# A two-layer graph network on one core: the edge weights and their high parts in 512-wide halves, the low parts of the stationary operands on VectorE, and the transposed adjacency loaded later at the head

## The chip, the core and the metric

The kernel runs on one core of a Trainium2 chip. The metric is device time in microseconds, the median over runs. TensorE multiplies, VectorE and ScalarE work elementwise and can read its results in PSUM, GpSimd works elementwise in SBUF, and SyncE issues the DMA transfers.

## The reference

For 8 graphs of 1024 nodes with 128 features, with the weighted adjacency matrix adj (1024 x 1024, float32):

```python
h = jnp.maximum(_layernorm(x, axis=-1), 0.0)
# entry layer: sum over neighbours, divided by the degree
degree = adjacency_matrix.sum(axis=-1)[:, :, None]
sum_neighbors = jnp.einsum('bid,bij->bjd', embeddings, cost_matrix) / degree
out = relu(jnp.einsum('bnk,dk->bnd', concatenate([embeddings, sum_neighbors]), W) + b)
x = x + out
h = jnp.maximum(_layernorm(x, axis=-1), 0.0)
# three convolutions, relu behind all but the last
h = h @ W + b
nh = h / jnp.maximum(norm, EPS)
ew = edge_weight * jnp.einsum('bij,bkj->bik', nh, nh)
h = jnp.einsum('bpq,bqc->bpc', ew, h)
# and x = x + h at the end
```

## The kernel before

**Phases and slots.** The work is 32 phases: for each graph g, phase (0, g) is the entry layer's sum over neighbours, and (1, g), (2, g), (3, g) are the three convolutions. `Plan.order` interleaves two graphs, so that the small steps of one are done under the large products of the other: (0,0), (0,1), (1,0), (1,1), (2,0), (2,1), (0,2), (3,0), (0,3), (3,1), (1,2) and so on. A phase has eight slots, q0 to q7, one for each block of 128 nodes. Slots number the whole program, and each engine walks through them in order.

**A slot.** In float32 precision each operand of a large product is split into a high part (rounded to the fast format F32R) and a low part (the rest), and three products are summed. For slot s of a convolution: TensorE forms the cosines of 128 against 1024 nodes in `gram`, a pair of PSUM buffers (L364, six matmuls of 512 columns, three slots ahead: COS_AHEAD); VectorE multiplies them by the inverse norm and adj_t into `ew` (L457, two slots ahead); ScalarE writes the high part `mov_hi` (L618, two ahead); GpSimd subtracts it from ew for the low part `mov_lo`, in halves (L736, one ahead); TensorE adds the products of mov_hi into `ysum` in `sum_high(s)` (L384, four matmuls) and those of mov_lo in `sum_low(s-1)`, one slot later (L393, two matmuls). In slot q7, sum_low(s) follows directly, since the phase ends there. In a sum phase the moving operand is adj itself: ScalarE makes mov_hi from it (L623), VectorE mov_lo (L466), and there are no cosines. The cosines of slot c wait until ew of slot c-2 has read their gram buffer.

**Around a phase.** When ysum is full, ScalarE copies both halves to `yt` (L668) once `item_done` has counted the last product; the first product of the next phase waits for it (y_read). Then follow, for a convolution, H (L407), val (L564), the transposes (L409), ht_hi and ht_lo (L686, L572), squares (L698), the inverse root (rec, pair, half, rnorm: L486 to L494) and the stationary operands sta_hi on ScalarE (L714) and `sta_lo` on GpSimd (L748). The plan puts each at a slot (`Plan.at`); sta_lo of a second convolution stands at slot q5 of the phase before. In the sum phases and at the head the layer norm (bn_stats, L474, to nbias, L499) and h_sb (L635) come in between.

**Loads.** adj and adj_t come in pairs of blocks of 1 MB (1024 KB; x is 512 KB a graph, the constants 640 KB). adj has three buffers: load k+3 waits until VectorE has made mov_lo of both blocks of load k. adj_t has a buffer for each of two graphs. SyncE issues all loads in the order of their due slots (the list `loads`).

## Time and profile before

| | |
|---|---|
| median of 3 timed runs | 856.03 us (854.97 to 862.48) |
| the profiled execution | 851.99 us |
| its span | 850.2 us |
| mean granted clock of TensorE | 0.978 of full speed |
| busy: TensorE, GpSimd, VectorE, ScalarE | 90%, 68%, 65%, 58% |

A busy TensorE is not TensorE at its best: a 512-wide matmul is listed with about 0.39 us, while the next one starts before it ends. Where the text speaks of TensorE's pace it takes the distance between starts.

### The profile page before, as it was taken

To read this page: it belongs to the slowest core of one execution; us is meant where nothing else is said; L and a number is where in the kernel's file an instruction comes from. 1 tells how busy PE (TensorE), PEld (TensorE's weight loads), DVE (VectorE), ACT (ScalarE), POOL (GpSimd) and SP (SyncE) were. 2 spreads that over 40 slices of the span, in tenths; PEclk is the share of its full clock that TensorE was granted. 3 is DMA by queue.
4 is the path that set the end of the run, shared out by engine and by line. 5 is a ranking of instruction groups with operands and counts; after the bars stand their busy time and mean duration, and the time that the engine had idled before them with its cause. 6 is when DMAs were issued, how large, how long until landed. Compare 5 with 4: busy or idle time off the path is not lost.

```text
span 850.2 us, 11329 instructions
## 1 busy us (share of the span) xinstructions
PE 763.0 (90%) x3712; PEld 624.9 (74%) x3712; DVE 550.2 (65%) x1092; ACT 489.8 (58%) x1081; POOL 575.1 (68%) x452
## 2 busy tenths in 40 slices
PE   4657889998899999998899999998899999999996
PEld 4546767786777777877677787776777787787775
DVE  5465556667777656565878765576777765665563
ACT  6445546575684565566667554457568456555462
POOL 1104479882747788895474879887174778889895
PEclk9889999999999999999999999999999999999999
DMA  9960200004443260001543450000454220000001
GB/s 353 410 232 1 74 1 2 1 1 149 166 156 100 99 222 2 1 1 53 205 142 121 150 195 28 1 1 1 148 186 138 100 100 25 1 1 2 1 0 50
DMA packets 34251, 76.89 MB, mean 90 GB/s; under 512 B 1296, under 2 KB 17680, under 8 KB 34192
## 3 DMA queue, kind: packets, MB, share of 16 engines
q1 hardware_dynamic: 34192, 76.16, 25.5%
q8 instruction: 30, 0.49, 0.2%
q14 instruction: 29, 0.24, 0.1%
HBM read 71.96 MB, written 4.19 MB: 90 GB/s over the span
## 4 chain that ended last, share of the span: by engine, by line
PE 44%; ACT 15%; POOL 15%; DVE 14%; issue 9%; DMA 2%; POOLq 0%; ACTq 0%; DVEq 0%
PE gram L364 16%; PE ysum L384 13%; POOL mov_lo L736 13%; PE stage L407 8%; PE ysum L393 6%; ACT squares L698 5%; DVE ew L457 5%; ACT mov_hi L618 3%; ACT val L635 3%; POOL sta_lo L748 3%; PE stage L409 2%; ACT ht_hi L686 2%; DVE pair L488 2%; DVE mov_lo L466 1%; DMA adj_sb<-in_adj 1%
## 5 line engine op out<-in xcount | busy, mean ns | idle before, releaser
L736 POOL TENSOR_TENSOR mov_lo<-ew,mov_hi 128x512 fp32r<-128x512 f32 x384 | 490.3, 1306 | 225.4 <-ACT mov_hi L618 212.1
L618 ACT ACTIVATE mov_hi<-ew 128x1024 fp32r<-128x1024 f32 x192 | 202.8, 1058 | 272.9 <-DVE ew L457 242.4
L457 DVE SCALAR_TENSOR_TENSOR ew<-gram,rnorm,adjt_sb 128x1024 f32<-128x1024 f32 x192 | 244.3, 1279 | 154.9 <-PE gram L364 138.6
L384 PE MATMUL ysum<-mov_hi,sta_hi 128*128 128x512 f32 x512 | 173.6, 410 | 25.6 <-ACT yt L668 13.0
L393 PE MATMUL ysum<-mov_lo,sta_hi 128*128 128x512 f32 x512 | 163.3, 399 | 24.3 <-POOL mov_lo L736 18.5
L384 PE MATMUL ysum<-mov_hi,sta_lo 128*128 128x512 f32 x512 | 164.8, 393 | 0.0
L393 PEld LDWEIGHTS ysum<-mov_lo,sta_hi 128*128 128x128 f32 x512 | 96.0, 188 | 58.1 <-POOL mov_lo L736 32.0
L384 PEld LDWEIGHTS ysum<-mov_hi,sta_hi 128*128 128x128 f32 x512 | 90.8, 190 | 47.8 <-issue 24.4
L364 PE MATMUL gram<-ht_hi,ht_lo 128*128 128x512 f32 x384 | 123.8, 394 | 1.5 <-DVE ew L457 1.5
L364 PE MATMUL gram<-ht_lo,ht_hi 128*128 128x512 f32 x384 | 123.8, 394 | 0.0
L364 PE MATMUL gram<-ht_hi 128*128 128x512 f32 x384 | 123.6, 393 | 0.0
L466 DVE TENSOR_TENSOR mov_lo<-adj_sb,mov_hi 128x1024 fp32r<-128x1024 f32 x64 | 83.0, 1316 | 48.8 <-ACT mov_hi L623 30.4
L384 PEld LDWEIGHTS ysum<-mov_hi,sta_lo 128*128 128x128 f32 x512 | 96.9, 189 | 19.5
L364 PEld LDWEIGHTS gram<-ht_lo,ht_hi 128*128 128x128 f32 x384 | 72.9, 190 | 15.8
L364 PEld LDWEIGHTS gram<-ht_hi,ht_lo 128*128 128x128 f32 x384 | 72.2, 188 | 16.7 <-DVE ew L457 2.0
L364 PEld LDWEIGHTS gram<-ht_hi 128*128 128x128 f32 x384 | 72.9, 190 | 15.7
L623 ACT ACTIVATE mov_hi<-adj_sb 128x1024 fp32r<-128x1024 f32 x64 | 67.4, 1053 | 25.0 <-DMA adj_sb<-in_adj 13.2
L748 POOL TENSOR_TENSOR sta_lo<-val,sta_hi 128x512 fp32r<-128x512 f32 x48 | 64.7, 1367 | 21.5 <-ACT sta_hi L714 21.5
L698 ACT ACTIVATE squares<-val 128x128 bf16<-128x128 f32 x192 | 56.8, 300 | 0.8
L407 PEld LDWEIGHTS stage<-cst,yt 128*128 128x128 f32 x384 | 50.8, 206 | 2.4
L409 PE MATMUL stage<-cst,val 128*128 128x128 f32 x256 | 36.5, 280 | 15.6 <-ACT val L635 15.0
L407 PE MATMUL stage<-cst,yt 128*128 128x128 f32 x384 | 50.4, 288 | 0.0
(43 smaller groups left out, 617.7 us busy)
## 6 DMA issues: line engine op xcount, KB each, us to landing
adj_sb<-in_adj SPq DMA_DIRECT2D x32, 1024.0 KB, 6.0
adjt_sb<-in_adj_t SPq DMA_DIRECT2D x32, 1024.0 KB, 5.1
x_sb<-in_x SPq DMA_DIRECT2D x8, 512.0 KB, 5.3
out<-x_sb SPq DMA_DIRECT2D x8, 512.0 KB, 3.2
cst<-in_consts SPq DMA_DIRECT2D x1, 640.0 KB, 4.9
```

The source lines that it names most:

```text
L364: mm = nc.tensor.matmul(gram[:, c % 2, part], sta[:, cols], mov[:, part], start=(sta is lo), stop=(sta is hi and mov is hi))
L384: mm = nc.tensor.matmul(ysum[:, part], sta[:, q * P:(q + 1) * P], mov_hi[:, s % RING_HI, part], start=(q == 0 and sta is hi), stop=False)
L393: mm = nc.tensor.matmul(ysum[:, part], sta_hi[p % 2][:, q * P:(q + 1) * P], mov_lo[:, s % RING_LO, part], start=False, stop=(q == NT - 1))
L407: mm = nc.tensor.matmul(stage[:, t, :], src[0], src[1], start=True, stop=True)
L409: mm = nc.tensor.transpose(stage[:, t, :], src, ident)
L457: nc.vector.scalar_tensor_tensor(out=ew[:, c % RING_EW, :], in0=gram[:, c % 2, :], scalar=rnorm[plan.cos_index[f, g] % 4][:, q:q + 1], in1 ...
L466: nc.vector.tensor_tensor(mov_lo[:, s % RING_LO, :], adj_tile(s), mov_hi[:, s % RING_HI, :].bitcast(F32), ALU.subtract).then_inc(lo_dve, 1)
L618: nc.scalar.activation(mov_hi[:, s % RING_HI, :], src, ACT.Copy).then_inc(hi_done, 1)
L623: nc.scalar.activation(mov_hi[:, s % RING_HI, :], src, ACT.Identity, accum_out=deg[k % 2][:, q:q + 1]).then_inc(hi_done, 1)
L698: a = nc.scalar.activation(squares[:, t % HT, :], val[i][:, t, :], ACT.Square, accum_out=ssum[i][:, t, 0:1])
L736: nc.gpsimd.tensor_tensor(mov_lo[:, s % RING_LO, cols], ew[:, c % RING_EW, cols], mov_hi[:, s % RING_HI, cols].bitcast(F32), ALU.subtract)\
L748: nc.gpsimd.tensor_tensor(tiles(sta_lo[p % 2][:, cols]), src[:, ts, :], tiles(sta_hi[p % 2][:, cols]).bitcast(F32), ALU.subtract)\
```

## The change

1. **Halves.** ew (L457) and mov_hi (L618) of a convolution are written in two instructions of 512 columns, each with a count of its own; sum_high and GpSimd's mov_lo wait for the half that they read. In a sum phase mov_hi stays one instruction that counts two.
2. **ysum in halves.** A new semaphore y_first is counted by the last product into the first half of ysum; ScalarE's first half of yt waits for it, and the second for item_done as before.
3. **sum_low at a phase's end.** Where the next phase has cosines, sum_low of slot q7 stands between the first three and the last three matmuls of the cosines that follow.
4. **sta_lo** goes from GpSimd to VectorE, in the same slot of the plan, ahead of the statistics of the entry layer (E_bn).
5. **adj_t at the head.** For graph 0 the four loads are due at slots 1, 1, 7 and 11, for graph 1 ten slots before their phase rather than 24.

```diff
@@ -313,7 +314,8 @@
...
                     free = -99 if g < 2 else NT * plan.pos[3, g - 2] + 2 * j
-                    loads.append((max(free, NT * plan.pos[1, g] + 2 * j - 24), 2, "adjt", g, j))
+                    ready = (1, 1, 7, 11)[j] if g == 0 else NT * plan.pos[1, g] + 2 * j - (10 if g == 1 else 24)
+                    loads.append((max(free, ready), 2, "adjt", g, j))
                 loads.append((plan.at["O_add", g] + 1, 3, "out", g, 0))
@@ -332,7 +334,7 @@
...
                     if g > 1:
-                        sp.wait_ge(ew_done, cos_item(NT * plan.pos[3, g - 2] + 2 * j + 1) + 1)
+                        sp.wait_ge(ew_done, 2 * cos_item(NT * plan.pos[3, g - 2] + 2 * j + 1) + 2)
                     sp.dma_start(adjt_sb[g % 2][:, 2 * j:2 * j + 2, :], rows(adj_t, g)[:, 2 * j:2 * j + 2, :])\
@@ -344,26 +346,28 @@
...
         def _(pe):
-            def cosines(s):
+            def cosines(s, portion=slice(0, 6)):
...
                 hi, lo = ht_hi[i], ht_lo[i]
-                if c >= 2:
-                    pe.wait_ge(ew_done, c - 1)
+                if c >= 2 and portion.start == 0:
+                    pe.wait_ge(ew_done, 2 * c - 2)
                 cols = slice(q * P, (q + 1) * P)
...
                     order = [(p, h) for p in products for h in range(2)]
-                for (sta, mov), h in order:
+                for (sta, mov), h in order[portion]:
                     if q == 0 and (sta, mov) == products[0]:
...
                                           start=(sta is lo), stop=(sta is hi and mov is hi))
-                mm.then_inc(cos_done, 1)
+                if portion.stop == 6:
+                    mm.then_inc(cos_done, 1)
@@ -371,13 +375,14 @@
...
                     pe.wait_ge(sta_lo_done[q // HT], n)
-                pe.wait_ge(hi_done, s + 1)
                 hi, lo = sta_hi[p % 2], sta_lo[p % 2]
...
                 for sta, h in order:
+                    if sta is hi:
+                        pe.wait_ge(hi_done, 2 * s + h + 1)
                     if q == 0 and sta is hi and p > 0:
@@ -392,6 +397,8 @@
...
                                           mov_lo[:, s % RING_LO, part], start=False, stop=(q == NT - 1))
+                    if h == 0 and q == NT - 1:
+                        mm.then_inc(y_first, 1)
                 mm.then_inc(item_done, 1)
@@ -415,9 +422,16 @@
...
                         sum_low(s - 1)
-                    if s % NT == NT - 1:
-                        sum_low(s)
-                if 0 <= s + COS_AHEAD < SLOTS and is_cos(s + COS_AHEAD):
+                ahead = 0 <= s + COS_AHEAD < SLOTS and is_cos(s + COS_AHEAD)
+                if 0 <= s < SLOTS and s % NT == NT - 1:
+                    if ahead:
+                        cosines(s + COS_AHEAD, slice(0, 3))
+                    sum_low(s)
+                    if ahead:
+                        cosines(s + COS_AHEAD, slice(3, 6))
+                elif ahead:
                     cosines(s + COS_AHEAD)
@@ -454,13 +468,14 @@
...
                     wait_low(dve, NT * plan.pos[plan.cos_order[old // NT]] + old % NT)
-                nc.vector.scalar_tensor_tensor(out=ew[:, c % RING_EW, :], in0=gram[:, c % 2, :],
-                                               scalar=rnorm[plan.cos_index[f, g] % 4][:, q:q + 1],
-                                               in1=adjt_sb[g % 2][:, q, :], op0=ALU.mult, op1=ALU.mult)\
-                    .then_inc(ew_done, 1)
+                for _, _, cols in HALVES:
+                    nc.vector.scalar_tensor_tensor(out=ew[:, c % RING_EW, cols], in0=gram[:, c % 2, cols],
+                                                   scalar=rnorm[plan.cos_index[f, g] % 4][:, q:q + 1],
+                                                   in1=adjt_sb[g % 2][:, q, cols], op0=ALU.mult, op1=ALU.mult)\
+                        .then_inc(ew_done, 1)
             def low_part(s):
-                dve.wait_ge(hi_done, s + 1)
+                dve.wait_ge(hi_done, 2 * s + 2)
                 if s >= RING_LO:
@@ -581,6 +596,14 @@
...
+                for f, g in plan.due("sta_lo", s):
+                    p = plan.pos[f, g]
+                    src = val[norm_of(f, g)[0]] if f else h_sb
+                    for h, ts, cols in HALVES:
+                        dve.wait_ge(sta_hi_done[h], plan.nth("sta_hi", (f, g)) + 1)
+                        nc.vector.tensor_tensor(tiles(sta_lo[p % 2][:, cols]), src[:, ts, :],
+                                                tiles(sta_hi[p % 2][:, cols]).bitcast(F32), ALU.subtract)\
+                            .then_inc(sta_lo_done[h], 1)
                 for g in plan.due("E_bn", s):
@@ -603,11 +626,7 @@
...
             def high_part(s):
-                if is_cos(s):
-                    c = cos_item(s)
-                    act.wait_ge(ew_done, c + 1)
-                    src = ew[:, c % RING_EW, :]
-                else:
+                if not is_cos(s):
                     if s % 2 == 0:
@@ -615,13 +634,17 @@
...
                 if is_cos(s):
-                    nc.scalar.activation(mov_hi[:, s % RING_HI, :], src, ACT.Copy).then_inc(hi_done, 1)
+                    c = cos_item(s)
+                    for h, _, cols in HALVES:
+                        act.wait_ge(ew_done, 2 * c + h + 1)
+                        nc.scalar.activation(mov_hi[:, s % RING_HI, cols], ew[:, c % RING_EW, cols], ACT.Copy)\
+                            .then_inc(hi_done, 1)
                 else:
...
                     nc.scalar.activation(mov_hi[:, s % RING_HI, :], src, ACT.Identity,
-                                         accum_out=deg[k % 2][:, q:q + 1]).then_inc(hi_done, 1)
+                                         accum_out=deg[k % 2][:, q:q + 1]).then_inc(hi_done, 2)
@@ -663,8 +686,11 @@
...
                         act.wait_ge(stage_full[1], yt_user(p) + 1)
-                    act.wait_ge(item_done, NT * (p + 1))
                     for h, _, cols in HALVES:
+                        if h == 0:
+                            act.wait_ge(y_first, p + 1)
+                        else:
+                            act.wait_ge(item_done, NT * (p + 1))
                         nc.scalar.activation(yt[:, cols], ysum[:, cols], ACT.Relu if f in (1, 2) else ACT.Copy)\
@@ -729,10 +755,10 @@
...
                 c = cos_item(s)
-                pool.wait_ge(hi_done, s + 1)
                 if s >= RING_LO:
...
                 for h, _, cols in HALVES:
+                    pool.wait_ge(hi_done, 2 * s + h + 1)
                     nc.gpsimd.tensor_tensor(mov_lo[:, s % RING_LO, cols], ew[:, c % RING_EW, cols],
@@ -740,14 +766,6 @@
...
                     low_part(s + LO_AHEAD)
-                for f, g in plan.due("sta_lo", s):
-                    p = plan.pos[f, g]
-                    src = val[norm_of(f, g)[0]] if f else h_sb
-                    for h, ts, cols in HALVES:
-                        pool.wait_ge(sta_hi_done[h], plan.nth("sta_hi", (f, g)) + 1)
-                        nc.gpsimd.tensor_tensor(tiles(sta_lo[p % 2][:, cols]), src[:, ts, :],
-                                                tiles(sta_hi[p % 2][:, cols]).bitcast(F32), ALU.subtract)\
-                            .then_inc(sta_lo_done[h], 1)
 def kernel(x, adj, L0_gnn_W, L0_gnn_b, L1_gnn_W0, L1_gnn_b0, L1_gnn_W1, L1_gnn_b1, L1_gnn_W2, L1_gnn_b2):
```

### Where instructions stand now

**SyncE, the head.** The rows are its DMA issues from the program's start; L323 and L331 and L336 are x, adj and adj_t (before):

```order
L323 DMA x_sb<-in_x 128x8x128
L325 DMA cst<-in_consts 128x1280
L323 DMA x_sb<-in_x 128x8x128
L331 DMA adj_sb<-in_adj 128x2x1024 x3
L336 DMA adjt_sb<-in_adj_t 128x2x1024 x5
L331 DMA adj_sb<-in_adj 128x2x1024
L336 DMA adjt_sb<-in_adj_t 128x2x1024
L331 DMA adj_sb<-in_adj 128x2x1024
L336 DMA adjt_sb<-in_adj_t 128x2x1024
L331 DMA adj_sb<-in_adj 128x2x1024
L336 DMA adjt_sb<-in_adj_t 128x2x1024
L331 DMA adj_sb<-in_adj 128x2x1024 x2
```

The same place in the changed kernel, where the lines are L325, L333 and L338:

```order
L325 DMA x_sb<-in_x 128x8x128
L327 DMA cst<-in_consts 128x1280
L325 DMA x_sb<-in_x 128x8x128
L333 DMA adj_sb<-in_adj 128x2x1024 x3
L338 DMA adjt_sb<-in_adj_t 128x2x1024 x2
L333 DMA adj_sb<-in_adj 128x2x1024 x3
L338 DMA adjt_sb<-in_adj_t 128x2x1024
L333 DMA adj_sb<-in_adj 128x2x1024 x2
L338 DMA adjt_sb<-in_adj_t 128x2x1024 x5
```

Two adj_t loads stand ahead of the fourth adj load, not five, and five more stand behind the eighth adj load, the last of graphs 0 and 1.

**VectorE, a phase of the second convolution** (the stretch from slot q4 of one phase into the next; the rows rec, pair, half, rnorm are the norm of the next phase). Before:

```order
L457 SCALAR_TENSOR_TENSOR ew<-gram,rnorm,adjt_sb 128x1024
L578 TENSOR_REDUCE var<-ssum 128x8
L486 RECIPROCAL rec<-pair 128x8
L488 SCALAR_TENSOR_TENSOR pair<-rec,var 128x8
L492 TENSOR_REDUCE half<-pair 128x8
L494 RECIPROCAL rnorm<-half 128x8
L457 SCALAR_TENSOR_TENSOR ew<-gram,rnorm,adjt_sb 128x1024 x5
L564 SCALAR_TENSOR_TENSOR val<-stage,rnorm,cst 128x128 x8
L457 SCALAR_TENSOR_TENSOR ew<-gram,rnorm,adjt_sb 128x1024 x2
```

The changed kernel, L472 is ew and L604 is sta_lo:

```order
L472 SCALAR_TENSOR_TENSOR ew<-gram,rnorm,adjt_sb 128x512 x2
L593 TENSOR_REDUCE var<-ssum 128x8
L501 RECIPROCAL rec<-pair 128x8
L503 SCALAR_TENSOR_TENSOR pair<-rec,var 128x8
L507 TENSOR_REDUCE half<-pair 128x8
L509 RECIPROCAL rnorm<-half 128x8
L472 SCALAR_TENSOR_TENSOR ew<-gram,rnorm,adjt_sb 128x512 x2
L604 TENSOR_TENSOR sta_lo<-val,sta_hi 128x512 x2
L472 SCALAR_TENSOR_TENSOR ew<-gram,rnorm,adjt_sb 128x512 x8
L579 SCALAR_TENSOR_TENSOR val<-stage,rnorm,cst 128x128 x8
L472 SCALAR_TENSOR_TENSOR ew<-gram,rnorm,adjt_sb 128x512 x4
```

Each ew is now two instructions of 512, and the two sta_lo stand between ew of slot q7 and ew of the next phase's slot 0; before they stood on GpSimd between two slots of mov_lo.

**TensorE, the last slot of such a phase** (L384 and L393 are the products of mov_hi and mov_lo into ysum, L364 the cosines). Before:

```order
L364 MATMUL gram<-ht_hi,ht_lo 128x512 x2
L364 MATMUL gram<-ht_lo,ht_hi 128x512 x2
L364 MATMUL gram<-ht_hi 128x512 x2
L384 MATMUL ysum<-mov_hi,sta_hi 128x512 x2
L384 MATMUL ysum<-mov_hi,sta_lo 128x512 x2
L393 MATMUL ysum<-mov_lo,sta_hi 128x512 x4
L364 MATMUL gram<-ht_hi,ht_lo 128x512 x2
L364 MATMUL gram<-ht_lo,ht_hi 128x512 x2
L364 MATMUL gram<-ht_hi 128x512 x2
```

The changed kernel, where they are L389, L398 and L367:

```order
L367 MATMUL gram<-ht_lo,ht_hi 128x512 x2
L367 MATMUL gram<-ht_hi 128x512 x2
L389 MATMUL ysum<-mov_hi,sta_hi 128x512 x2
L389 MATMUL ysum<-mov_hi,sta_lo 128x512 x2
L398 MATMUL ysum<-mov_lo,sta_hi 128x512 x2
L367 MATMUL gram<-ht_hi,ht_lo 128x512 x2
L367 MATMUL gram<-ht_lo,ht_hi 128x512
L398 MATMUL ysum<-mov_lo,sta_hi 128x512 x2
L367 MATMUL gram<-ht_lo,ht_hi 128x512
L367 MATMUL gram<-ht_hi 128x512 x2
```

The four products of mov_lo stood together (x4). Now the last two, those of slot q7, stand in the middle of the six cosines of the next phase's slot 2.

## Rows read from the trace of the kernel before

**Rows 1.** The page, part 1: busy us, share of the span, instructions.

```profile
PE 763.0 (90%) x3712; PEld 624.9 (74%) x3712; DVE 550.2 (65%) x1092; ACT 489.8 (58%) x1081; POOL 575.1 (68%) x452
```

**Rows 2.** Busy time by stretch of the core, with clock, DMA share and GB/s.

```profile
0.00:58.00 58.00, 31.34 (x140) 25.28 (x140) 32.70 (x99) 31.10 (x65) 6.80 (x8) 0.91 0.93 362
58.00:115.00 57.00, 46.48 (x214) 37.56 (x214) 29.59 (x63) 29.50 (x74) 24.57 (x20) 0.91 0.09 31
115.00:850.00 735.00, 685.18 (x3358) 562.10 (x3358) 487.88 (x930) 429.21 (x944) 543.77 (x425) 0.99 0.22 74
```

**Rows 3.** Waits: who waits for whom, us in total, times, longest.

```profile
PEld ysum L393 <- POOL mov_lo L736: 32.0, 34, 2.0
...
PE ysum L393 <- POOL mov_lo L736: 18.5, 21, 1.7
...
ACT mov_hi L623 <- DMA adj_sb<-in_adj: 13.2, 5, 7.1
PE ysum L384 <- ACT yt L668: 13.0, 10, 2.0
...
PE gram L364 <- DVE ew L457: 1.5, 1, 1.5
```

**Rows 4.** Timeline, TensorE, a phase end: start, us, instruction, count, [idle before].

```profile
338.01 0.61 PE L384 MATMUL ysum<-mov_hi,sta_lo 128*128 128x512 f32 x2
338.46 1.24 PE L393 MATMUL ysum<-mov_lo,sta_hi 128*128 128x512 f32 x3
340.44 0.51 PE L393 MATMUL ysum<-mov_lo,sta_hi 128*128 128x512 f32 x1 [0.73 <-POOL mov_lo L736]
340.78 0.63 PE L364 MATMUL gram<-ht_hi,ht_lo 128*128 128x512 f32 x2
```

**Rows 5.** Timeline of GpSimd, same phase, and one at 390 us.

```profile
332.84 2.54 POOL L736 TENSOR_TENSOR mov_lo<-ew,mov_hi 128x512 fp32r<-128x512 f32 x2 [1.85 <-ACT mov_hi L618]
335.35 2.56 POOL L748 TENSOR_TENSOR sta_lo<-val,sta_hi 128x512 fp32r<-128x512 f32 x2
337.85 12.58 POOL L736 TENSOR_TENSOR mov_lo<-ew,mov_hi 128x512 fp32r<-128x512 f32 x10
...
390.23 3.50 POOL L736 TENSOR_TENSOR mov_lo<-ew,mov_hi 128x512 fp32r<-128x512 f32 x2 [1.50 <-ACT mov_hi L618]
```

**Rows 6.** Timeline of VectorE, same two places.

```profile
333.13 1.03 DVE L488 SCALAR_TENSOR_TENSOR pair<-rec,var 128x8 f32<-128x8 f32 x1
...
334.52 2.44 DVE L457 SCALAR_TENSOR_TENSOR ew<-gram,rnorm,adjt_sb 128x1024 f32<-128x1024 f32 x2
...
386.10 0.17 DVE L488 SCALAR_TENSOR_TENSOR pair<-rec,var 128x8 f32<-128x8 f32 x1
...
391.23 3.59 DVE L466 TENSOR_TENSOR mov_lo<-adj_sb,mov_hi 128x1024 fp32r<-128x1024 f32 x2 [2.16 <-ACT mov_hi L623]
```

**Rows 7.** Groups of instructions by form: busy us, mean ns, idle before.

```profile
L618 ACT ACTIVATE mov_hi<-ew 128x1024 fp32r<-128x1024 f32 x192 | 202.8, 1058 | 272.9 <-DVE ew L457 242.4 <-POOL mov_lo L736 28.6
...
L572 DVE TENSOR_TENSOR ht_lo<-stage,ht_hi 128x512 fp32r<-128x512 f32 x48 | 31.1, 685 | 27.3 <-ACT ht_hi L686 27.3
...
L714 ACT ACTIVATE sta_hi<-val 128x512 fp32r<-128x512 f32 x48 | 27.4, 622 | 0.0
```

**Rows 8.** Timelines of the head: SyncE's loads, VectorE, ScalarE.

```profile
4.03 8.90 SPq L336 DMA_DIRECT2D adjt_sb<-in_adj_t  x5
19.27 0.37 SPq L331 DMA_DIRECT2D adj_sb<-in_adj  x1
...
8.35 1.64 DVE L474 BATCH_NORM_STATS2 bn<-x_sb 128x6 f32<-128x128 f32 x8
...
11.56 1.13 ACT L714 ACTIVATE sta_hi<-h_sb 128x512 fp32r<-128x512 f32 x2
...
17.03 3.19 ACT L635 ACTIVATE h_sb<-x_sb,nbias,rstd 128x128 f32<-128x128 f32 x8 [0.15 <-PE stage L407]
...
31.52 1.06 ACT L623 ACTIVATE mov_hi<-adj_sb 128x1024 fp32r<-128x1024 f32 x1 [7.13 <-DMA adj_sb<-in_adj]
```

More of the change, by code:

```diff
@@ L247, in build @@
         item_done = sem("item_done")
+        y_first = sem("y_first")
         y_read = by_half("y_read")
```

## The prediction, made before the changed kernel ran

> **What bounds the kernel now.** I read the page's busy times first. TensorE is busy 763.0 of 850.2 us and no other engine passes 68% [rows 1], so the time is TensorE's work plus what TensorE waits. The table of stretches shows where it waits: in the first 58 us it is busy only 31.3 us while the DMA engines are 93% busy; from 58 to 115 us a chain of small steps keeps it waiting; from 115 us on it is busy 685 of 735 us [rows 2]. The table of waits names the causes: GpSimd's mov_lo, with 21 waits of the matmuls of L393 (18.5 us) and 34 of their weight loads, then yt, with 10, and on ScalarE 13.2 us for adj in five waits, all at the head [rows 3].
>
> The timeline shows one phase end from the inside. From one row to the next, two 512-wide matmuls take 0.45 us, so one takes 0.227 us. The four products of mov_lo that close the phase start at 338.46 and should be through 0.91 us later, at 339.37; the next cosines start at 340.78 [rows 4]. That is 1.41 us lost, and the wait that the row of 340.44 reports (0.73) is only its last piece. GpSimd explains it: mov_lo of slot q6 ran from 332.84, the two sta_lo from 335.35 to 337.85, and then mov_lo without a pause, so q7's pieces came late [rows 5]. A slot of a convolution is 12 such matmuls, 2.72 us; GpSimd's two halves of mov_lo take 2.54. It keeps up with TensorE but has no 2.5 us to spare for sta_lo.
>
> **The change, part by part.**
>
> *sta_lo leaves GpSimd.* With it gone GpSimd can start q7's mov_lo at about 335.2 instead of 337.85, and it is done near 338.9. In the new order q7's products are wanted only at 339.6, since half of the cosines of the next phase's slot 2 stands before them (3 x 0.227). The wait at the phase end goes. Its size is 1.41 here; 21 waits at about 1.25 (between the reported mean, 18.5/21 = 0.88, and 1.41) give **-26 us**.
>
> *sta_lo arrives on VectorE.* No row shows it there, so I bound it. A 512-wide subtraction with one input in PSUM takes 0.685 us [rows 7]; here both inputs are in SBUF. The rows show what this means beside GpSimd: the 128x8 "pair" operation, whose inputs are both in SBUF, takes 0.17 us at 386.10 but 1.03 at 333.13, where it ends with the first half of the mov_lo that GpSimd began at 332.84; and two 1024-wide subtractions of VectorE took 3.59 us beside two of GpSimd that took 3.50 [rows 5, 6]. They took turns, each for a whole instruction. Less the one 1.27 that VectorE waited in between, its two took 1.16 each, which is 0.58 for 512 columns. So one sta_lo pair costs 1.2 us alone, about 2.5 when only its second half waits for GpSimd, and 2 x (1.27 + 0.6) = 3.7 when both do. Were there no turns, sta_lo would be 1.2 us, the stall below nothing and the sum 813.5; with them it is 819.5.
>
> The Trainium skill (SBUF — State Buffer, Who interferes with whom) says that a VectorE instruction with two SBUF inputs and a GpSimd instruction that reads SBUF exclude each other for the whole instruction, which speaks against this part of the change. By that rule the sum is the 819.5 with turns; the trace agrees, with 1.03 against 0.17.
>
> What is queued behind sta_lo is ew of the next slot, and behind that TensorE: the cosines of slot s+2 reuse the gram buffer that ew of slot s reads. Follow the phase of [rows 4, 6]. ScalarE's and VectorE's halves shorten the chain before (the next engine starts after a 512-wide half of 0.6 us, not after 1.06 or 1.22), so ew of q7 starts near 333.8 instead of 334.52 and ends at 335.15. It is queued ahead of sta_lo. If VectorE gets in first, sta_lo ends at 337.6 and ew of the next slot 0 at 338.8; if GpSimd does, at 338.9 and 340.1. Its user, the cosines of the next slot 2, now stands at 338.91. So the stall is 0 or about 1.2 us. VectorE asks some 0.2 us earlier, because GpSimd must first wait for a ScalarE half; I take 0.5 us on average, in the 13 phases where sta_lo stands among the late slots: **+6** (bounds 0 and +16).
>
> *ew and mov_hi in halves.* By the nearest rows ScalarE goes from 1.06 to 2 x 0.62 per slot and VectorE from 1.22 to 2 x 0.685 [rows 6, 7]: 0.18 and 0.15 us more, 35 us and 29 us over 192 slots. Both engines have more idle time than that (58% and 65% busy, [rows 1]), and mov_hi of a slot starts about 0.6 us earlier, since the first half of ew releases it. I cost it at nothing; if the idle time were gone it would be 0.2 us a slot.
>
> *ysum read in halves.* The first half is released one matmul earlier, 0.23 us. Ten waits for yt stand in the table (13.0 us, [rows 3]): **-2.5**. Longer ones, where ScalarE comes to yt late, stay.
>
> *adj_t behind adj at the head.* Before, five adj_t loads of 1 MB stood in the queue between the third and the fourth adj load; the fourth was issued at 19.27 and ScalarE could start on it only at 31.52, after 7.13 us of waiting [rows 8]. At 362 GB/s [rows 2] 1.05 MB takes 2.9 us, so three loads fewer are 8.7 us less in front. Now x, the constants, three adj and two adj_t are 7.0 MB, through by about 21 us. But sta_lo of the first graph now stands on VectorE ahead of the statistics of the second, and waits for sta_hi until 12.2: the statistics start at 13.4 rather than 8.35, and h_sb on ScalarE at about 18.3 rather than 17.03 [rows 8]. The release of the fourth adj load slips from 19.27 to some 20.7, it lands near 26, and ScalarE is ready for it at 25.7. Of the 13.2 us waited for adj I give 2 to what is left of the waits and 1.3 to the slip: **-10** (bounds -6 and -13). The adj_t loads put off are needed only by the first cosines, which come after the 58 us of this stretch.
>
> The profiled execution has a span of 850.2 us and a time of 852.0; 852.0 - 26 + 6 - 2.5 - 10 = 819.5. The median of the timed runs, 856.03, is 4 above it, their lowest 3; I add 1.5 for that and forecast **821 us**.
>
> **The rivals.**
> - *VectorE becomes the wait.* GpSimd gets in first nearly always, or ew is late in all 24 convolution phases. The stall of 1.2 then takes the place of the 1.25 removed, and holds up the products of mov_lo behind it: 24 x 1.2 = 29 instead of 6, 842 to 844 us. For it: pair's 1.03. Against: 0.2 us of lead.
> - *The head gives little.* Only three adj buffers, each load released by VectorE's mov_lo, which now comes later; the waits return elsewhere: 827 to 831.
> - *The phase ends stay.* GpSimd was late because ew was late, not for sta_lo: only head and yt gain, 838 to 846. Against it: GpSimd runs 12.58 us without a pause after sta_lo [rows 5].
> - *Everything hides* and the stall is 0: 808 to 814.
> - *Slower.* Each half of sta_lo waits for two GpSimd instructions in a row, not one: 2 x 1.27 more. Then ew is 3.7 us late in each of 24 phases, +89 in place of +6: about 903. It decides from a stall of 1.6 us per phase (38.5/24). Against it: the turns of 3.59 beside 3.50 [rows 5, 6].
>
> **How the numbers follow.** Forecast (808 to 832, with everything hidden at its lower end) 0.68, VectorE's wait 0.16, a head with little 0.07, phase ends that stay 0.06, slower 0.03. The range 808 to 842 leaves out most of the last two and part of the second. About 1% is what a measurement can tell from no change: below 847.5 lie all but the last and a few of the others, so faster 0.93, within 1% 0.04, slower 0.03.
>
> **What would show it.** Right: waits of L393 for GpSimd under 5 us in total; ScalarE's wait for adj under 4 us and the second graph's chain begun some 10 us earlier; sta_lo on VectorE between 0.6 and 1.9 us each, bimodal; TensorE from 115 us on with about 25 us less idle. Wrong: waits of the gram matmuls for ew of more than 10 us in total, which were 1.5 us before; or sta_lo halves over 2 us.

## The result, and the profile after

| | before | after |
|---|---|---|
| median, on the same chip | 855.5 us (850.63 to 862.48) | 841.73 us (840.54 to 843.92) |
| span of the profiled execution | 850.2 us | 838.8 us |
| ratio after/before | | 0.985, 95% interval 0.981 to 0.989 |

The kernel became 1.5% faster, 14 us where 35 were forecast. Some executions of a kernel come out over 1.5% slower than its fastest one; ratios leave them out and medians do not, and of the runs below only e5 has one.

In the changed kernel's rows L389 and L398 are the products of mov_hi and mov_lo into ysum, L367 the cosines, L472 ew, L640 mov_hi of a convolution and L646 of a sum phase, L694 yt, L740 sta_hi, L762 mov_lo and L604 sta_lo. The page's part 1 and the stretches that answer to [rows 1, 2] (us, then busy us and instructions of TensorE, its weight loads, VectorE, ScalarE, GpSimd, then clock, DMA share, GB/s):

```profile
PE 765.8 (91%) x3712; PEld 622.2 (74%) x3712; DVE 629.3 (75%) x1348; ACT 515.1 (61%) x1273; POOL 503.1 (60%) x388
```

```profile
0.00:58.00 58.00, 36.94 (x178) 30.10 (x179) 37.14 (x107) 35.19 (x76) 0.20 (x4) 0.91 0.96 360
58.00:115.00 57.00, 45.95 (x209) 36.82 (x208) 38.48 (x85) 30.10 (x79) 29.32 (x22) 0.91 0.09 32
115.00:838.80 723.80, 682.89 (x3329) 555.30 (x3327) 553.63 (x1159) 449.78 (x1120) 473.60 (x362) 0.99 0.22 75
```

VectorE is 79 us busier and GpSimd 72 us less. From 115 us on TensorE is idle 723.8 - 682.9 = 40.9 us where it was 735 - 685.2 = 49.8 [rows 2]: 9 us less, not 25. The waits, against [rows 3]:

```profile
PE ysum L389 <- ACT yt L694: 22.0, 17, 2.9
...
PEld gram L367 <- DVE ew L472: 12.0, 24, 2.1
...
PE ysum L389 <- DVE sta_lo L604: 5.1, 2, 2.8
...
PE gram L367 <- DVE ew L472: 3.8, 4, 1.7
...
ACT mov_hi L646 <- DMA adj_sb<-in_adj: 3.4, 1, 3.4
...
PEld ysum L398 <- POOL mov_lo L762: 3.1, 4, 0.9
```

GpSimd's mov_lo has all but gone from the list (the page's row of L398 gives it 1.4 us of the matmuls' idle time; it was 18.5). In its place stand yt, 22.0 us where it was 13.0, and sta_lo, 5.1 us in two waits where it was 3.0 in one. The page's rows of the changed operations, against [rows 7]:

```profile
L640 ACT ACTIVATE mov_hi<-ew 128x512 fp32r<-128x512 f32 x384 | 228.9, 629 | 263.2 <-DVE ew L472 205.2
L472 DVE SCALAR_TENSOR_TENSOR ew<-gram,rnorm,adjt_sb 128x512 f32<-128x512 f32 x384 | 267.5, 742 | 91.5 <-PE gram L367 79.5
...
L604 DVE TENSOR_TENSOR sta_lo<-val,sta_hi 128x512 fp32r<-128x512 f32 x48 | 53.1, 1148 | 10.7 <-ACT sta_hi L740 10.7
```

**An ordinary phase end**, in VectorE's, GpSimd's, ScalarE's and TensorE's timelines (start, us, instruction, count, [idle before]):

```profile
328.60 1.37 DVE L472 SCALAR_TENSOR_TENSOR ew<-gram,rnorm,adjt_sb 128x512 f32<-128x512 f32 x2
329.88 2.38 DVE L604 TENSOR_TENSOR sta_lo<-val,sta_hi 128x512 fp32r<-128x512 f32 x2
332.18 2.71 DVE L472 SCALAR_TENSOR_TENSOR ew<-gram,rnorm,adjt_sb 128x512 f32<-128x512 f32 x4
```

```profile
330.20 3.22 POOL L762 TENSOR_TENSOR mov_lo<-ew,mov_hi 128x512 fp32r<-128x512 f32 x2 [0.73 <-ACT mov_hi L640]
```

```profile
333.04 2.53 ACT L640 ACTIVATE mov_hi<-ew 128x512 fp32r<-128x512 f32 x4 [2.40 <-DVE ew L472]
335.47 1.07 ACT L694 ACTIVATE yt<-ysum 128x512 f32<-128x512 f32 x2
```

```profile
336.19 0.47 PE L389 MATMUL ysum<-mov_hi,sta_hi 128*128 128x512 f32 x1 [0.46 <-ACT yt L694]
```

The pair of sta_lo takes 2.38 us beside a GpSimd whose pair takes 3.22 instead of 2.54. The four halves of ew behind it come late, so do the four mov_hi, and yt stands behind those in ScalarE's program and starts without a pause at 335.47. TensorE's matmuls of the phase were through by then; it waits for yt.

**A phase end at which the entry layer's statistics follow sta_lo** (E_bn; three such ends, at 157.8, 359.2 and 559.7 us):

```profile
355.54 2.38 DVE L604 TENSOR_TENSOR sta_lo<-val,sta_hi 128x512 fp32r<-128x512 f32 x2
357.85 1.40 DVE L472 SCALAR_TENSOR_TENSOR ew<-gram,rnorm,adjt_sb 128x512 f32<-128x512 f32 x2
359.17 1.63 DVE L489 BATCH_NORM_STATS2 bn<-x_sb 128x6 f32<-128x128 f32 x8
360.83 0.64 DVE L493 BATCH_NORM_AGGREGATE mean<-bn 128x2 f32<-128x6 f32 x8
...
361.59 2.72 DVE L472 SCALAR_TENSOR_TENSOR ew<-gram,rnorm,adjt_sb 128x512 f32<-128x512 f32 x4
```

```profile
362.45 1.21 ACT L640 ACTIVATE mov_hi<-ew 128x512 fp32r<-128x512 f32 x2 [2.54 <-DVE ew L472]
363.57 1.06 ACT L694 ACTIVATE yt<-ysum 128x512 f32<-128x512 f32 x2
```

```profile
360.81 0.63 PE L367 MATMUL gram<-ht_hi 128*128 128x512 f32 x2
364.29 0.47 PE L389 MATMUL ysum<-mov_hi,sta_hi 128*128 128x512 f32 x1 [2.86 <-ACT yt L694]
```

The last two products into ysum started from 360.11 on (the row of 0.63 us, not shown). ScalarE could have read ysum from about 360.7 and was idle, but its next instruction was mov_hi of a later slot, and that waited 2.54 us for ew. So yt, for which everything was ready, started at 363.57.

A measure that runs through all kernels is the distance between the first yt of one phase and of the next, from the starts in ScalarE's timeline. For the eight phases that follow the first yt at 263.2 us (before) and its counterparts, and for the group of eight after them:

| kernel | first yt | distances | eight | next eight | a late phase |
|---|---|---|---|---|---|
| before | 263.2 | 25.8 26.2 25.9 26.4 26.9 22.9 26.8 19.0 | 199.9 | 203.3 | 25.9 |
| after | 257.0 | 27.5 25.6 25.3 28.1 26.9 21.3 26.8 19.5 | 201.0 | 199.5 | 25.3 |
| e1 | 254.9 | 25.8 26.2 25.9 26.5 29.5 21.7 27.4 19.0 | 201.9 | 199.9 | 25.9 |
| e2 | 252.8 | 26.6 25.4 24.7 25.5 25.2 21.7 26.1 18.8 | 193.8 | 193.0 | 24.7 |
| e4 | 253.6 | 28.4 25.6 24.8 25.1 26.2 21.3 26.6 20.3 | 198.2 | 197.9 | 24.8 |
| e6 | 250.7 | 26.2 25.4 25.1 26.3 25.3 21.7 25.1 18.9 | 194.0 | 193.9 | 25.3 |
| e9 | 255.3 | 25.8 25.4 24.7 26.7 26.8 22.2 27.1 19.4 | 198.0 | 198.1 | 24.7 |
| e10 | 259.8 | 25.9 25.4 25.1 27.5 26.5 22.2 25.8 19.5 | 198.0 | 198.3 | 25.1 |
| e12 | 253.9 | 26.6 25.4 24.7 24.7 24.4 21.4 26.0 20.5 | 193.7 | 192.8 | 24.7 |

In the middle of the program the changed kernel is hardly faster than before. Its third yt comes at 105.2 instead of 113.7: 8.5 us. From there to the last of the two groups it takes 657.5 - 105.2 = 552.3 us against 666.4 - 113.7 = 552.7, and then 0.6 us less in each late phase. The kernels e1 to e12 are those of the next section.

### The profile page after: what moved, and what is told of

Same layout as the page of the kernel before. It is cut to its first block, busy times and chain, and to the rows that moved or that the text cites. A ratio compares the mean times of both kernels' runs of the same rounds, so it can differ in the third digit from the quotient of the medians.

```text
span 838.8 us, 11770 instructions
## 1 busy us (share of the span) xinstructions
PE 765.8 (91%) x3712; PEld 622.2 (74%) x3712; DVE 629.3 (75%) x1348; ACT 515.1 (61%) x1273; POOL 503.1 (60%) x388
## 3 DMA queue, kind: packets, MB, share of 16 engines
q1 hardware_dynamic: 34192, 76.16, 25.5%
## 4 chain that ended last, share of the span: by engine, by line
PE 52%; DVE 26%; ACT 11%; issue 8%; POOL 2%; DMA 1%; ACTq 0%; DVEq 0%; POOLq 0%
PE gram L367 20%; PE ysum L389 17%; DVE ew L472 7%; PE ysum L398 7%; PE stage L414 6%; DVE sta_lo L604 4%; PE stage L416 3%; ACT mov_hi L640 3%; ACT val L658 3%; DVE mov_lo L481 3%; DVE bn L489 3%; ACT squares L724 2%; POOL mov_lo L762 2%; ACT yt L694 1%; DVE pair L503 1%
## 5 line engine op out<-in xcount | busy, mean ns | idle before, releaser
L762 POOL TENSOR_TENSOR mov_lo<-ew,mov_hi 128x512 fp32r<-128x512 f32 x384 | 502.9, 1335 | 327.9 <-ACT mov_hi L640 267.3
L640 ACT ACTIVATE mov_hi<-ew 128x512 fp32r<-128x512 f32 x384 | 228.9, 629 | 263.2 <-DVE ew L472 205.2
L472 DVE SCALAR_TENSOR_TENSOR ew<-gram,rnorm,adjt_sb 128x512 f32<-128x512 f32 x384 | 267.5, 742 | 91.5 <-PE gram L367 79.5
L389 PE MATMUL ysum<-mov_hi,sta_hi 128*128 128x512 f32 x512 | 176.0, 414 | 29.1 <-ACT yt L694 22.0
L389 PE MATMUL ysum<-mov_hi,sta_lo 128*128 128x512 f32 x512 | 165.4, 394 | 0.0
L398 PE MATMUL ysum<-mov_lo,sta_hi 128*128 128x512 f32 x512 | 158.2, 391 | 2.1 <-POOL mov_lo L762 1.4
L389 PEld LDWEIGHTS ysum<-mov_hi,sta_hi 128*128 128x128 f32 x512 | 91.2, 190 | 58.5 <-issue 38.7
L367 PE MATMUL gram<-ht_hi,ht_lo 128*128 128x512 f32 x384 | 127.2, 403 | 4.1 <-DVE ew L472 3.8
L367 PE MATMUL gram<-ht_lo,ht_hi 128*128 128x512 f32 x384 | 128.9, 397 | 0.0
L367 PE MATMUL gram<-ht_hi 128*128 128x512 f32 x384 | 124.7, 396 | 0.0
L398 PEld LDWEIGHTS ysum<-mov_lo,sta_hi 128*128 128x128 f32 x512 | 95.7, 188 | 26.1 <-POOL mov_lo L762 3.1
L389 PEld LDWEIGHTS ysum<-mov_hi,sta_lo 128*128 128x128 f32 x512 | 96.9, 189 | 18.6
L481 DVE TENSOR_TENSOR mov_lo<-adj_sb,mov_hi 128x1024 fp32r<-128x1024 f32 x64 | 81.4, 1297 | 18.5 <-PE ysum L398 10.9
L367 PEld LDWEIGHTS gram<-ht_hi,ht_lo 128*128 128x128 f32 x384 | 71.2, 190 | 25.8 <-DVE ew L472 12.0
L367 PEld LDWEIGHTS gram<-ht_lo,ht_hi 128*128 128x128 f32 x384 | 73.7, 192 | 16.2
L367 PEld LDWEIGHTS gram<-ht_hi 128*128 128x128 f32 x384 | 73.5, 191 | 16.1
L646 ACT ACTIVATE mov_hi<-adj_sb 128x1024 fp32r<-128x1024 f32 x64 | 67.4, 1053 | 13.6 <-PE ysum L389 5.9
L604 DVE TENSOR_TENSOR sta_lo<-val,sta_hi 128x512 fp32r<-128x512 f32 x48 | 53.1, 1148 | 10.7 <-ACT sta_hi L740 10.7
L416 PE MATMUL stage<-cst,val 128*128 128x128 f32 x256 | 37.8, 284 | 20.7 <-ACT val L658 18.8
L416 PEld LDWEIGHTS stage<-cst,val 128*128 128x128 f32 x256 | 29.7, 144 | 29.9 <-issue 23.4
```

Source lines behind the costliest of these rows:

```text
L367: mm = nc.tensor.matmul(gram[:, c % 2, part], sta[:, cols], mov[:, part], start=(sta is lo), stop=(sta is hi and mov is hi))
L389: mm = nc.tensor.matmul(ysum[:, part], sta[:, q * P:(q + 1) * P], mov_hi[:, s % RING_HI, part], start=(q == 0 and sta is hi), stop=False)
L398: mm = nc.tensor.matmul(ysum[:, part], sta_hi[p % 2][:, q * P:(q + 1) * P], mov_lo[:, s % RING_LO, part], start=False, stop=(q == NT - 1))
L416: mm = nc.tensor.transpose(stage[:, t, :], src, ident)
L472: nc.vector.scalar_tensor_tensor(out=ew[:, c % RING_EW, cols], in0=gram[:, c % 2, cols], scalar=rnorm[plan.cos_index[f, g] % 4][:, q:q + 1 ...
L481: nc.vector.tensor_tensor(mov_lo[:, s % RING_LO, :], adj_tile(s), mov_hi[:, s % RING_HI, :].bitcast(F32), ALU.subtract).then_inc(lo_dve, 1)
```

## The experiments

The kernel before had medians of 856.5 us on the chip of e1 to e4, 852.8 on that of e5 to e8, 851.7 on those of e9 to e11 and of e12; ratios are to these. Differences below are of medians. Where two kernels ran on different chips, the differences of the ratios (x 855 us) and of the spans say how sure they are; the main ones stand at the end of the section.

**e1: the head alone.** The kernel before with the changed due times of adj_t (part 5 of the change), nothing else.

> The kernel before with the fifth part of the change alone (adj_t behind adj at the head). In the trace of the changed kernel the yt of the third phase of graph pair 0 comes 8.5 us earlier than before (105.2 against 113.7), and sta_lo still delays the second graph's statistics there; without sta_lo on VectorE this delay is gone. Theory A (head and steady part are separate terms): 8 to 11 us less than before, 845 us, ratio about 0.989. Theory B (the head's gain is lost again at the first phases that VectorE or ScalarE pace): under 4 us less, 851 to 853.

Measured: 842.68 us, ratio 0.983 (0.978 to 0.988), span 840.6. The head's own part is worth 850.2 - 840.6 = 9.6 us by the spans and 9.9 by the third yt (103.8 where it was 113.7), but 13.8 by the medians and 14 by the ratio; theory A had 8 to 11. **Everything else in the change together is worth 840.6 - 838.8 = 1.8 us** by the spans, 1.0 by the medians, and by the ratios it costs 1.6; the prediction had 22.5 for it. The wait of L394 for GpSimd, 18.5 us in 21 waits, was untouched.

**e2: sta_lo back on GpSimd.** The changed kernel, with

```diff
-                        dve.wait_ge(sta_hi_done[h], plan.nth("sta_hi", (f, g)) + 1)
-                        nc.vector.tensor_tensor(tiles(sta_lo[p % 2][:, cols]), src[:, ts, :],
...
+                        pool.wait_ge(sta_hi_done[h], plan.nth("sta_hi", (f, g)) + 1)
+                        nc.gpsimd.tensor_tensor(tiles(sta_lo[p % 2][:, cols]), src[:, ts, :],
```

> The changed kernel with sta_lo back on GpSimd, all else kept. Theory A (sta_lo on VectorE is what took the steady gain back, since two VectorE instructions that read two SBUF inputs take turns with GpSimd, 2.38 us a pair, and ew, mov_hi and yt queue behind): the yt waits of TensorE fall from 22 to under 12 us; GpSimd's wait returns at the phase ends but half of it is covered by the moved cosines: 830 to 838 us. Theory B (sta_lo's move was worth its price; without it the phase ends wait for GpSimd again): 845 to 850 us, with waits of mov_lo's matmuls of 10 us or more. Theory C (the halves' longer ew is the cost): within 2 us of the changed kernel, 840 to 843.

Measured: **817.36 us**, ratio 0.955 (0.951 to 0.959). This is the fastest median of all the kernels, 24 us under the changed one, and 13 us under the lowest time that any of the three theories gave. Its waits:

```profile
PE ysum L389 <- ACT yt L686: 12.1, 10, 2.3
...
PEld ysum L398 <- POOL mov_lo L754: 5.6, 14, 0.9
...
PE ysum L398 <- POOL mov_lo L754: 1.7, 4, 0.5
```

GpSimd does sta_lo again, and TensorE's matmuls still wait only 1.7 us for mov_lo. GpSimd's timeline:

```profile
321.44 2.55 POOL L754 TENSOR_TENSOR mov_lo<-ew,mov_hi 128x512 fp32r<-128x512 f32 x2 [1.34 <-ACT mov_hi L632]
323.95 2.55 POOL L766 TENSOR_TENSOR sta_lo<-val,sta_hi 128x512 fp32r<-128x512 f32 x2
326.47 15.03 POOL L754 TENSOR_TENSOR mov_lo<-ew,mov_hi 128x512 fp32r<-128x512 f32 x12
```

This is the same picture as [rows 5], with the same 2.5 us of sta_lo in it. What differs is when it begins, measured against TensorE's first product of mov_hi of the same slot q7. The rows of TensorE, before, in e2 and in e6 (below, e2 without the moved cosines), and GpSimd's of e6:

```profile
337.56 0.62 PE L384 MATMUL ysum<-mov_hi,sta_hi 128*128 128x512 f32 x2
```

```profile
326.83 0.61 PE L389 MATMUL ysum<-mov_hi,sta_hi 128*128 128x512 f32 x2
```

```profile
325.20 0.61 PE L389 MATMUL ysum<-mov_hi,sta_hi 128*128 128x512 f32 x2
...
327.40 0.50 PE L398 MATMUL ysum<-mov_lo,sta_hi 128*128 128x512 f32 x1 [0.45 <-POOL mov_lo L748]
```

```profile
324.81 3.79 POOL L748 TENSOR_TENSOR mov_lo<-ew,mov_hi 128x512 fp32r<-128x512 f32 x3
```

Before, GpSimd went on from sta_lo to mov_lo of q7 0.29 us behind that product (337.85 against 337.56); in e2 0.36 us ahead of it (326.47 against 326.83) and in e6 0.39 ahead (324.81 against 325.20). So the halves start it about 0.7 us earlier, with sta_lo in its place, and the last product into ysum follows 2.20 us behind the first of mov_hi (e6, 327.40 - 325.20) where it was 2.88 (340.44 - 337.56).

**e3 and e11: ew in one instruction**, in the changed kernel (e3) and in that of e2 (e11):

```diff
-                for _, _, cols in HALVES:
-                    nc.vector.scalar_tensor_tensor(out=ew[:, c % RING_EW, cols], in0=gram[:, c % 2, cols],
...
-                        .then_inc(ew_done, 1)
+                nc.vector.scalar_tensor_tensor(out=ew[:, c % RING_EW, :], in0=gram[:, c % 2, :],
...
+                    .then_inc(ew_done, 2)
```

> The changed kernel with ew in one instruction of 1024 that counts two; mov_hi stays in halves. VectorE is then about 0.15 us shorter per slot (267.5 us of 384 halves against 244.3 of 192 whole ones), mov_hi starts 0.6 us later per slot. Theory A (VectorE's queue is the bound where the statistics stand at a phase end): ew and yt there come up to 0.5 us earlier, 836 to 840 us. Theory B (latency is the bound: the first half's early release is what counts): 843 to 848 us.

> The changed kernel with sta_lo on GpSimd and ew in one instruction of 1024, mov_hi still in halves. Halves made the gain: the kernel without the moved cosines but with halves gave 820.1 us, the head alone 842.7. Theory A (the early first half of ew, 0.6 us earlier for mov_hi and mov_lo, carries it): 825 to 832 us. Theory B (mov_hi in halves carries it, since GpSimd starts half a ScalarE instruction earlier): 816 to 821 us.

Measured: e3 850.73 us, ratio 0.993 (0.991 to 0.996), 9 us slower than the changed kernel (12 by the spans, 7 by the ratios), more than theory B gave; e11 827.87, ratio 0.971 (0.968 to 0.974), 10.5 us slower than e2, as by its theory A. So the halves of ew are worth about 10 us wherever sta_lo stands, although they cost VectorE 268.2 - 244.7 = 23.5 us of work. In e11 the matmuls wait 5.9 us in 17 waits for mov_lo and 16.2 for yt, where e2 has 1.7 and 12.1.

**e4: yt first.** The changed kernel; in ScalarE's program the read of ysum stands ahead of mov_hi of slot s+2:

```diff
-                if 0 <= s + HI_AHEAD < SLOTS:
-                    high_part(s + HI_AHEAD)
-
                 for f, g in plan.due("y", s):
...
+                if 0 <= s + HI_AHEAD < SLOTS:
+                    high_part(s + HI_AHEAD)
```

> The changed kernel with yt ahead of mov_hi of slot s+2 in ScalarE's program at a phase end. In the trace of the changed kernel TensorE waits 22.0 us for yt in 17 waits, up to 2.9, and yt at 363.57 stands behind a mov_hi that itself waited 2.54 us for ew. Theory A (the phase ends now wait for ScalarE's order): the waits for yt fall under 8 us and the time to 828 to 834 us. Theory B (VectorE's lateness is the bound whatever ScalarE does): the wait moves to the next mov_hi or ew, the time stays at 839 to 843 us.

Measured: 831.27 us, ratio 0.971 (0.966 to 0.976), 10.5 us faster than the changed kernel. The waits for yt fall to 4.9 us, and part of what they had covered shows as a wait of the cosines:

```profile
PEld gram L367 <- DVE ew L472: 19.8, 27, 2.1
PE gram L367 <- DVE ew L472: 10.3, 13, 1.7
...
PE ysum L389 <- ACT yt L691: 4.9, 7, 1.3
```

Of the 24 us that sta_lo costs on VectorE, this order gives back under half: ew is late all the same, and where TensorE no longer waits for yt it waits for gram.

**e5 and e12: the same with sta_lo on GpSimd.** e5 is e2 with the edit of e4; e12 is e2 with yt first for the convolutions only (f > 0), behind mov_hi as before for the sum phases.

> The changed kernel with sta_lo on GpSimd and yt ahead of mov_hi of slot s+2 on ScalarE. The first alone gave 817.4 us, the second alone 831.3 (changed kernel 841.7). Theory A (two separate waits: VectorE's lateness and ScalarE's order): with sta_lo away 12.1 us of waits for yt are left, most of it goes: 808 to 813 us. Theory B (one cause, VectorE's lateness; both runs relieve the same wait): yt ahead of mov_hi only delays mov_hi, 815 to 820 us.

> The kernel of e2 (sta_lo back on GpSimd, the rest of the change kept), with the read of ysum moved ahead of the next slot's mov_hi in ScalarE's program for the phases of the convolutions alone; after a phase that only sums adj it stays behind mov_hi, as in e2. Theory A: what is left of the waits at phase ends in e2 (12.1 us for yt in ten waits) is yt queued behind a mov_hi that itself waits for ew, and e5 gave back what it gained by putting yt of the summing phases first (its second interval of eight was 30.7 us where e2 had 26.6). Then this kernel is 5 to 9 us below e2's 817.4: 808 to 813 us, with waits for yt under 6 us in total and that interval near 26.6. Theory B: reading ysum first only moves the wait to the mov_hi behind it, as in e5 where nothing was gained: 815 to 820 us.

Measured: e5 819.44 us (812.49 to 826.38), ratio 0.958 (0.950 to 0.966); e12 820.61 us (817.89 to 824.24), ratio 0.963 (0.958 to 0.967). By median and ratio neither beats e2 (817.36, 0.955); e5's four runs lie 14 us apart, two of them under e2's, so for e5 a small gain is not excluded. In e12 the waits for yt are 10.3 us in seven, not under 6. The table of distances shows the give-back: 25.5 and 25.2 became 24.7 and 24.4, but 18.8 became 20.5, so the eight sum to 193.7 against 193.8. Moving the read helped where ew was late (e4) and brought nothing here; e12 fits theory B, 815 to 820, within its scatter.

**e6: the halves without the moved cosines.** e2 with the order of the kernel before at the phase end, sum_low(s) ahead of all six cosines.

```diff
-                    if ahead:
-                        cosines(s + COS_AHEAD, slice(0, 3))
                     sum_low(s)
-                    if ahead:
-                        cosines(s + COS_AHEAD, slice(3, 6))
-                elif ahead:
+                if ahead:
                     cosines(s + COS_AHEAD)
```

> The changed kernel with sta_lo on GpSimd and the last sum_low ahead of all six cosines, as before the change. Theory A (GpSimd, which still makes sta_lo, is late for the last mov_lo by about half of what it was, and the moved cosines cover 0.68 us of it at some 20 phase ends): 828 to 834 us, waits of mov_lo's matmuls for GpSimd 8 us or more. Theory B (halves alone make GpSimd early enough): 816 to 821 us.

Measured: 820.05 us, ratio 0.962 (0.958 to 0.967). Against e1 it differs by the halves alone (ew, mov_hi, and the read of ysum): 842.7 - 820.1 = **22.6 us**, as by theory B. The waits of L398 for GpSimd are 6.9 us in 16, none over 0.5, where e1 has 18.5 in 21, up to 1.7. The moved cosines add the last 2.7 us (e2); the intervals of e2 and e6 touch, so that this is 0 to 6.

**e8: the moved cosines alone**, on the kernel of e1 (the edit of part 3, nothing in halves).

> The kernel before with adj_t behind adj at the head and the last sum_low in the middle of the six cosines, nothing else. The head alone gave 842.7 us. Theory A (the wait for GpSimd at a phase end, 1.1 to 1.3 us, is covered for 0.68 us at the 20 phase ends with cosines behind): 12 us less than the head alone, 828 to 833 us. Theory B (the cosines moved ahead wait for ew, or yt becomes late by the same 0.68): 840 to 844 us.

Measured: 843.88 us, ratio 0.991 (0.988 to 0.994), no gain over e1. The wait for GpSimd falls from 18.5 to 13.8 us and that for yt rises from 13.2 to 17.0: with half the cosines ahead of it the last product, and so yt, comes later.

**e7: sta_lo on VectorE without the halves**, on the kernel of e1.

> The kernel before with adj_t behind adj at the head and sta_lo on VectorE, no halves, no moved cosines. The head alone gave 842.7 us. Theory A (sta_lo on VectorE costs in any surroundings, through ew, mov_hi and yt queued behind it, about as much as the wait for GpSimd that it removes): 840 to 850 us. Theory B (it costs only with the longer ew in halves; alone it frees GpSimd and saves the phase ends): 825 to 835 us.

Measured: 852.86 us, ratio 0.998 (0.995 to 1.001), above even theory A: what the head gained is gone. The move that was to bring 26 costs **10 us** here and 24 beside the halves. It does lower the wait for mov_lo, from 18.5 to 11.2 us, and raises that for yt from 13.2 to 19.2.

**e9 and e10: VectorE's time and its turns, apart.** Both are e2 with two spare instructions on VectorE where sta_lo stood, whose results nothing reads. e9 has a reduction over 512 columns, with one SBUF input; e10 a subtraction of only 16 columns, with two. Both keep the wait for sta_hi in VectorE's queue.

```diff
+                for f, g in plan.due("sta_lo", s):
+                    for h, ts, cols in HALVES:
+                        dve.wait_ge(sta_hi_done[h], plan.nth("sta_hi", (f, g)) + 1)
...
+                        nc.vector.tensor_reduce(spare[:, 4 * h:4 * h + 4], tiles(cst[:, 0:HALF]), AX, ALU.max)
```

and in e10 `nc.vector.tensor_tensor(spare[:, 16 * h:16 * h + 16], cst[:, 0:16], cst[:, 16:32], ALU.subtract)`.

> The changed kernel with sta_lo on GpSimd (817.4 us alone), and at the place where it stood on VectorE two spare reductions there over 128x512 with one SBUF input each, behind the same waits for sta_hi: VectorE's own time and waits of sta_lo, but no turns with GpSimd; the result is not used. Theory A (the price of 24 us is the turns with GpSimd): 819 to 825 us. Theory B (it is VectorE's own 1.2 us at that place and the wait for sta_hi in its queue): 832 to 842 us.

> The same kernel with, in place of the reductions, two spare subtractions of VectorE over 128x16 with both inputs in SBUF: next to no time of their own (0.1 us), but each waits for GpSimd's running instruction, up to 1.27 us. The result is not used. Theory A (turns): 828 to 838 us. Theory B (own time): 818 to 822 us.

Measured: e9 830.26 us, ratio 0.975 (0.971 to 0.979), 13 us over e2 and between its two theories; e10 835.79 us, ratio 0.981 (0.978 to 0.985), 18 us over e2, as by theory A. The instructions, from the view of one line, e9 and then e10 (duration min/median/max in ns):

```profile
L607 DVE TENSOR_REDUCE spare<-cst x64: 673/676/687, 13.9 to 797.0; 128x4 f32<-128x512 f32 x64
```

```profile
L607 DVE TENSOR_TENSOR spare<-cst x64: 161/860/1330, 13.9 to 803.0; 128x16 f32<-128x16 f32 x64
```

Sixteen columns with two SBUF inputs hold VectorE up as long as 1.33 us, and cost the kernel at least as much as 512 columns with one: in the two groups of eight phases of the table both lose the same (198.0 to 198.3, e2 193.8 and 193.0), and what e10 loses beyond e9 stands before (its first yt comes at 259.8, e9's at 255.3) and in the late phases. 13 and 18 apart are 24 together, not 31. The two runs share the wait for sta_hi (14.5 us in nine waits in e9, 18.6 in 21 in e10), which was not run alone; so VectorE's time and its turns are each shown to cost, but how the 24 us divide is not.

**The main differences, three ways** (us):

| | medians | spans | ratios x 855 |
|---|---|---|---|
| the head (the kernel before to e1) | -13.8 | -9.6 | -14 |
| the halves (e1 to e6) | -22.6 | -21.8 | -18 |
| the moved cosines beside them (e6 to e2) | -2.7 | -1.7 | -6 |
| sta_lo to VectorE beside them (e2 to the changed kernel) | +24.4 | +21.7 | +26 |
| sta_lo to VectorE without them (e1 to e7) | +10.2 | +9.0 | +13 |
| ew alone back in one instruction (e2 to e11) | +10.5 | +8.8 | +14 |
| spare instructions, 512 columns, one SBUF input (e2 to e9) | +12.9 | +11.1 | +17 |
| spare instructions, 16 columns, two (e2 to e10) | +18.4 | +17.3 | +22 |

Each difference has one sign by all three, and all but that of the moved cosines one order of size.

## Why the prediction was wrong

The direction was right, and 841.7 lies in the range, at its upper end; the forecast of 821 gave more than twice the gain. That it was off by no more than 21 us is luck: two errors of twice that size and of that size had opposite signs. The move of sta_lo was summed as -26 + 6 = -20 and is +24.4 beside the halves, 44 us worse; the halves, with those of ysum, were summed as -2.5 and are -22.6, 20 us better. By its steps:

- **The head, -10: right.** The statistics of the second graph began at 13.25 us, as foreseen (13.4), h_sb at 18.00 (18.3), the fourth adj load was issued at 20.22 (20.7). ScalarE's waits for adj fell from 13.2 to 3.4 us, and the later chain began at 43.97 instead of 52.45. e1 gives 9.6 by the spans and 14 by medians and ratio, just beyond the bound of 13.
- **"sta_lo leaves GpSimd", -26: the gain exists, its cause was wrong.** The waits at the phase ends did go (18.5 to 1.4 us). But e7 has sta_lo off GpSimd and keeps 11.2 of them, and e2 has it on GpSimd and keeps 1.7. The step that failed is the sentence "It keeps up with TensorE but has no 2.5 us to spare for sta_lo". GpSimd's rate was right (2.54 of 2.72 us a slot); what lacked was an early start, and that comes from the halves. The rival "The phase ends stay" named this cause, GpSimd late because ew was late; it was set aside with 0.06 because GpSimd ran without a pause after sta_lo, which e2 does too.
- **"ew and mov_hi in halves", nothing: wrong by about 20 us** (e1 to e6; about half of it is ew's, e2 against e11). The prediction itself found that mov_hi starts 0.6 us earlier, and then costed only the added work. The chain ew, mov_hi, mov_lo was what TensorE waited for, so the shorter chain was the gain. The step counted busy time where the start of the last link was the limit.
- **"sta_lo arrives on VectorE", +6: it was +24** (e2 against the changed kernel), beyond the bound of 16. The instruction was priced well: its pair takes 2.38 us at 13 phase ends from 115 us on (2.5 was given), 1.29 beside an idle GpSimd (1.2) and 3.0 at the worst, and its halves are bimodal (median 693 ns, longest 1786). The stall was looked for in one place only, the cosines that wait for gram. Those waits rose from 1.5 to 3.8 us. The other way, ew to mov_hi to yt, was not followed: yt needs nothing from ew but stands behind mov_hi on ScalarE. e4 removes that queue and gets 10.5 us back. Nor did the sum follow sta_lo into the phase ends where the statistics stand between it and the next ew for 361.6 - 359.2 = 2.4 us more (28.1 us for that phase, 25.5 in e2).
- **ysum in halves, -2.5:** not run alone; it is part of the 22 us. The waits for yt are 8.2 us in e6 and 13.2 in e1.
- **The moved cosines** were counted only as cover, and are worth 0 to 6 us.

Together, by medians from e1 at 842.7: halves -22.6, moved cosines -2.7, sta_lo +24.4, which is 841.7. (It adds up by construction, since each kernel is one step from the last.) The rival "VectorE becomes the wait" named 842 to 844 and the right engine. Its mechanism was still the stall at gram; and of the two signs set for the prediction being wrong, waits of the gram matmuls over 10 us and halves of sta_lo over 2 us, neither appeared. The sign "right", 25 us less idle from 115 us on, was the one that spoke: it was 9.

The Trainium skill (SBUF — State Buffer, Who interferes with whom) lets a VectorE instruction with two SBUF inputs and a GpSimd instruction that reads SBUF exclude each other. e10 agrees, with 161 to 1330 ns for the same 16 columns. The rule alone is not the price of the move: e9, whose instructions were never held up (673 to 687 ns), still lost 13 us.

What stays open: why e12 pays 1.7 us in the sum phase (18.8 to 20.5), how much of the 20 us the halves of mov_hi and of ysum bring each, and what the wait for sta_hi in VectorE's queue costs by itself.

## What to carry to other kernels

Where the waits end in a chain over three engines, price each edit by how much earlier the last link starts, and not by the busy time that it adds: cutting two links into halves, with the read of ysum, was worth about 20 us and cost 24 us of VectorE's time. Before work is moved to an engine with idle time, follow what is queued behind it through the next engine's program order as well, down to instructions that need nothing from it. And run the change without its moved part: here the version without it, e2, takes 817 us against 842.
